# Embedding tower with a compressed interaction network: the first two chunks' pair loads dealt over both DMA queues, and the MLP context's three products folded into one contraction

**Profile.** The page is one execution under the profiler, slowest core; times in us unless marked ns, Lnnn a source line. Parts: engine busy times, 40 slices in busy tenths (PEclk is TensorE's granted clock), DMA queues, the critical chain, the costliest instruction groups (busy, mean ns, idle before and its releaser), DMA issues.

```text
span 2408.4 us, 32379 instructions
## 1 busy us (share of the span) xinstructions
PE 2343.9 (97%) x7936; PEld 1499.0 (62%) x7936; DVE 2253.5 (94%) x2241; ACT 1305.4 (54%) x1534; POOL 2001.8 (83%) x1284
## 2 busy tenths in 40 slices
PE   2899999999999999999999999999999999999999
PEld 1566666666666666666666666666666666666655
DVE  3799999999999999999999999999999999999973
ACT  2455555555555555555555555555555555555542
POOL 5888898898888889889888888988888888898630
PEclk9999999999999999999999999999999999999999
DMA  7977887787787788778778778877877887887610
GB/s 196 229 189 201 220 214 186 211 232 179 207 229 199 193 217 213 187 211 235 178 207 226 199 194 217 225 179 211 231 182 203 226 204 191 214 225 182 197 57 1
DMA packets 403715, 475.43 MB, mean 197 GB/s; under 512 B 171409, under 2 KB 180625, under 8 KB 403425
## 3 DMA queue, kind: packets, MB, share of 16 engines
q1 hardware_dynamic: 304055, 310.13, 52.8%
q10 hardware_dynamic: 79163, 159.95, 21.6%
q0 software_dynamic: 20480, 5.15, 1.8%
HBM read 465.41 MB, written 9.71 MB: 197 GB/s over the span
## 4 chain that ended last, share of the span: by engine, by line
PE 95%; POOL 2%; DMA 2%; issue 1%; SPq 0%; ACT 0%; DVE 0%; ACTq 0%; POOLq 0%
PE z L718 92%; POOL rows L515 1%; DMA xb<-x_rows 1%; POOL low L546 1%; DMA rows<-table,index 0%; PE x L813 0%; PE z L832 0%; PE prod_dve L813 0%; PE z L834 0%; PE z L791 0%; PE z L837 0%; SPq L426 0%; DMA x_rows<-rows 0%; PE x L814 0%; PE x L815 0%
## 5 line engine op out<-in xcount | busy, mean ns | idle before, releaser
L546 POOL TENSOR_TENSOR low<-prod_pool,high 128x1024 fp32r<-128x1024 f32 (+1 forms) x576 | 1379.4, 2395 | 206.8 <-ACT high L886 200.1
L718 PE MATMUL z<-prod_whole,w_whole 128*128 128x512 f32 (+2 forms) x2432 | 1130.5, 594 | 42.2 <-DVE prod_whole L601 42.2
L718 PE MATMUL z<-high,w_high 128*128 128x512 f32 (+1 forms) x1792 | 864.4, 482 | 17.9 <-ACT high L886 13.7
L886 ACT ACTIVATE high<-prod_pool 128x1024 fp32r<-128x1024 f32 (+1 forms) x576 | 611.0, 1061 | 407.5 <-DVE prod_pool L601 234.5
L718 PEld LDWEIGHTS z<-prod_whole,w_whole 128*128 128x128 f32 (+2 forms) x2432 | 461.8, 190 | 426.9 <-issue 365.6
L718 PE MATMUL z<-high,w_low 128*128 128x512 f32 (+1 forms) x1792 | 708.4, 395 | 0.0
L515 POOL DMA_INDIRECT rows<-table,index x640 | 611.1, 955 | 116.0 <-issue 102.2
L601 DVE TENSOR_TENSOR prod_pool<-xh,x 128x1024 f32<-128x1024 f32 x512 | 622.8, 1216 | 36.4 <-ACT x L864 33.3
L601 DVE TENSOR_TENSOR prod_whole<-xh,x 128x1024 f32<-128x1024 f32 (+1 forms) x576 | 615.6, 1096 | 6.1
L886 ACT ACTIVATE high<-prod_dve 128x1024 fp32r<-128x1024 f32 (+2 forms) x384 | 338.8, 882 | 481.6 <-DVE prod_dve L601 319.3
L718 PE MATMUL z<-low,w_high 128*128 128x512 f32 (+1 forms) x1664 | 554.4, 427 | 0.6 <-POOL low L546 0.6
(11 more groups left out here) (59 smaller groups left out, 405.2 us busy)
## 6 DMA issues: line engine op xcount, KB each, us to landing
xh<-x_rows SPq DMA_DIRECT2D x63, 2560.0 KB, 17.7
xh<-x_rows ACTq DMA_DIRECT2D x63, 2432.0 KB, 19.2
xb<-x_rows SPq DMA_DIRECT2D x128, 546.0 KB
xb<-x_rows SPq DMA_DIRECT2D x63, 468.0 KB
xa<-x_rows SPq DMA_DIRECT2D x191, 78.0 KB
rows<-table,index POOLq DMA_INDIRECT x640
xh<-x_rows SPq DMA_DIRECT2D x65, 128.0 KB, 20.5
x_rows<-rows SPq DMA_DIRECT2D x256, 20.0 KB
```

The lines of the kernel that those rows point to most:

```text
L546: pool.tensor_tensor(low[0:g.rows, g.split_slot, 0:n, :], prod_pool[0:g.rows, g.slot, 0:n, :], high[0:g.rows, g.split_slot, 0:n, :].bitcas ...
L718: return pe.matmul(z[stage][:, :], weights[0:g.rows, table[stage, g.tiles[i]], :], src[0:g.rows, i, :], start=g.begins_layer and first, st ...
L886: act.activation(high[0:g.rows, g.split_slot, 0:n, :], src[0:g.rows, 0:n, :], ACT.Copy).then_inc(high_ready, 1)
```

**Timings so far.**

| | us |
|---|---|
| time, median of 3 runs (lowest to highest) | 2412.33 (2410.93 to 2412.48) |
| the profiled execution's own time | 2410.21 |
| its span | 2408.4 |
| PE busy | 2343.9 (97%) |
| VectorE (DVE) busy | 2253.5 (94%) |
| GpSimd (POOL) busy | 2001.8 (83%) |
| ScalarE (ACT) busy | 1305.4 (54%) |

**Reference program.**

```python
# B = 2048 examples, 39 fields, D = 16, all float32
e = stack([tbl_f[ids[:, f]] for f in range(39)], axis=1)        # (B, 39, 16)
x0 = xk = e
for idx, (W, b) in enumerate(3 layers):                         # W: 39 x fields of xk x 128
    z = relu(einsum('bhd,bkd,hks->bsd', x0, xk, W) + b)
    if idx != 2:
        xk = z[:, :64]; direct.append(z[:, 64:])
    else:
        direct.append(z)
f = concatenate(direct, axis=1).sum(-1)                         # (B, 256)
h = concatenate([f, dense_ctx], axis=1)                         # (B, 272): 16 columns of context
h = maximum(h @ W_top1 + b_top1, 0)                             # 512
h = maximum(h @ W_top2 + b_top2, 0)                             # 256
y = h @ W_top3
```

**Modification.** Chunk 0's and chunk 1's pairs are cut into four parts, two asked for by SyncE (shift 0, and the first four tiles of shift 1) and two by ScalarE (the rest of shift 1, and shift 2). For chunk 1 ScalarE asks for its two parts after the second split group of layer 1, and for the odd fields, which it asked for there before, after the sixth. From chunk 2 on SyncE asks for all parts, now seven transfers in place of six. In the MLP the context's rows are written three times into a 128-row operand, at partitions 0, 32 and 64, zeros elsewhere, and so are its weights; VectorE turns the weights at 32 and the inputs at 64 into low parts in place. One matmul of 128 rows then gives the sum of the three products.

```diff
@@ -64,8 +64,16 @@
 
 
 LAST_OUT_AFTER, XA_AFTER, FIRST_OUT_AFTER = 5, 4, 5
+
+PAIR_PARTS = [(0, 0, T0), (1, 0, 4), (1, 4, T0), (2, 0, (SHIFTS - 2 + JT - 1) // JT)]
+BY_SP = 2
+X0_LOADS = JT + len(PAIR_PARTS)
 T1, T2 = 512, 256
 CTX = 16
+
+
+CTX_LOW_WEIGHTS, CTX_LOWS = 32, 64
+CTX_ROWS = 128
 MB = 512
 MSTEPS = B // MB
 
@@ -241,8 +249,8 @@
         n1, n2 = T1 // 128, T2 // 128
         wt1_sb = flat[:, 0:2 * T1].rearrange("p (i n) -> p i n", n=T1)
         wt2_sb = flat[:, 1024:1024 + n1 * T2].rearrange("p (i n) -> p i n", n=T2)
-        wt1c_sb = flat[0:CTX, 2048:2048 + T1]
-        ctx_sb = flat[0:CTX, 2560:2560 + B]
+        wt1c_sb = flat[0:CTX_ROWS, 2048:2048 + T1]
+        ctx_sb = flat[0:CTX_ROWS, 2560:2560 + B]
         feats = flat[:, 4608:4608 + 2 * B].rearrange("p (i b) -> p i b", b=B)
         h1 = xh[1][:, 0:n1, :]
         h2 = xh[1][:, n1:n1 + n2, :]
@@ -264,10 +272,10 @@
             w = weights[:, :, :].rearrange("p t s -> p (t s)")
             x = products[:, :, :, :].rearrange("p s i n -> p (s i) n")
             return {"wt1": w[:, 0:2 * T1].rearrange("p (i n) -> p i n", n=T1),
-                    "wt1c": w[0:CTX, 2 * T1:3 * T1],
+                    "wt1c": w[0:CTX_ROWS, 2 * T1:3 * T1],
                     "wt2": w[:, 3 * T1:3 * T1 + n1 * T2].rearrange("p (i n) -> p i n", n=T2),
                     "feats": [x[:, 0:2, :], x[:, 2:4, :]],
-                    "ctx": [w[0:CTX, CTX_AT:CTX_AT + MB], w[0:CTX, CTX_AT + MB:CTX_AT + 2 * MB]],
+                    "ctx": [w[0:CTX_ROWS, CTX_AT + m * MB:CTX_AT + (m + 1) * MB] for m in range(2)],
                     "h1": x[:, 4:4 + n1, :]}
 
 
@@ -383,16 +391,16 @@
         def load_second_fields(engine, part):
             load_fields(engine, Chunk(0, 0), part, second_fields_loaded, SECOND, HALF_TILE)
 
-        def load_pairs(engine, c, shifts):
+        def load_pairs(engine, c, parts):
             of = rows_of(c)
-            for jj in shifts:
-                n = (SHIFTS - jj + JT - 1) // JT
+            step = of.ap[0][0]
+            for jj, first, end in parts:
                 at = slice(jj * F, (jj + 1) * F)
-                engine.dma_start(xa[at, :], of[0:F, :]).then_inc(x0_loaded, 16)
-                step = of.ap[0][0]
-                shifted = bass.AP(tensor=of.tensor, offset=of.offset + jj * step,
-                                  ap=[[step, F], [JT * step, n], [1, CN]])
-                engine.dma_start(xb[at, 0:n, :], shifted).then_inc(x0_loaded, 16)
+                if first == 0:
+                    engine.dma_start(xa[at, :], of[0:F, :]).then_inc(x0_loaded, 16)
+                shifted = bass.AP(tensor=of.tensor, offset=of.offset + (jj + JT * first) * step,
+                                  ap=[[step, F], [JT * step, end - first], [1, CN]])
+                engine.dma_start(xb[at, first:end, :], shifted).then_inc(x0_loaded, 16)
 
         firsts = [g for stage in range(3) for g in PLAN[stage, 0]]
         N_GROUPS = len(firsts)
@@ -445,7 +453,7 @@
                 if not c.known or c.n >= 1:
 
                     wait_made(sp, 0, c - 1)
-                load_pairs(sp, c, range(2 if c.known and c.n == 0 else JT))
+                load_pairs(sp, c, PAIR_PARTS[:BY_SP] if c.known and c.n < 2 else PAIR_PARTS)
                 if not c.known or c.n >= 2:
 
                     wait_made(sp, 2, c - 2)
@@ -631,7 +639,7 @@
 
             def layer0(c):
 
-                dve.wait_ge(x0_loaded, (c.n + 1) * 2 * JT * 16)
+                dve.wait_ge(x0_loaded, (c.n + 1) * X0_LOADS * 16)
                 dve.wait_ge(xa_copied, c.n + 1)
                 products(0, c, xb, xa_ps)
 
@@ -677,14 +685,21 @@
             def mlp_low_part(i):
                 name, src = mlp_weights[i]
                 dve.wait_ge(mlp_high, i + 1)
-                dve.tensor_tensor(lo[name], src, hi[name].bitcast(f32),
-                                  ALU.subtract).then_inc(mlp_low, 1)
+                rounded, into = hi[name], lo[name]
+                if name == "wt1c":
+                    rows = slice(CTX_LOW_WEIGHTS, CTX_LOW_WEIGHTS + CTX)
+                    src, rounded = src[rows], rounded[rows]
+                    into = rounded
+                dve.tensor_tensor(into, src, rounded.bitcast(f32), ALU.subtract).then_inc(mlp_low, 1)
 
             def inputs_low_parts(m):
                 for i, (name, src) in enumerate(mlp_inputs(m)):
                     dve.wait_ge(inputs_high, 2 * m + i + 1)
-                    dve.tensor_tensor(lo[name][m % 2], src, hi[name][m % 2].bitcast(f32),
-                                      ALU.subtract).then_inc(inputs_low, 1)
+                    rounded, into = hi[name][m % 2], lo[name][m % 2]
+                    if name == "ctx":
+                        src, rounded = src[CTX_LOWS:CTX_LOWS + CTX], rounded[CTX_LOWS:CTX_LOWS + CTX]
+                        into = rounded
+                    dve.tensor_tensor(into, src, rounded.bitcast(f32), ALU.subtract).then_inc(inputs_low, 1)
 
             for i in range(FIRST_LAYER):
                 mlp_low_part(i)
@@ -807,12 +822,11 @@
                     ks = [((hi["wt1"][:, i, js], lo["wt1"][:, i, js]),
                            (hi["feats"][m % 2][:, i, :], lo["feats"][m % 2][:, i, :]))
                           for i in range(2)]
-                    ks.append(((hi["wt1c"][:, js], lo["wt1c"][:, js]),
-                               (hi["ctx"][m % 2], lo["ctx"][m % 2])))
                     for i, ((wh, wl), (xhi, xlo)) in enumerate(ks):
                         pe.matmul(z_h1[j], wh, xhi, start=i == 0, stop=False)
                         pe.matmul(z_h1[j], wl, xhi, start=False, stop=False)
-                        mm = pe.matmul(z_h1[j], wh, xlo, start=False, stop=i == 2)
+                        pe.matmul(z_h1[j], wh, xlo, start=False, stop=False)
+                    mm = pe.matmul(z_h1[j], hi["wt1c"][:, js], hi["ctx"][m % 2], start=False, stop=True)
                     mm.then_inc(hidden1_done, 1)
                 if m:
                     third_layer(m - 1)
@@ -871,7 +885,7 @@
 
             def copy_xa(c):
 
-                act.wait_ge(x0_loaded, (c.n + 1) * 2 * JT * 16)
+                act.wait_ge(x0_loaded, (c.n + 1) * X0_LOADS * 16)
                 if not (c.known and c.n == 0):
                     wait_made(act, 0, c - 1)
                 act.activation(xa_ps[0:JT * F, :], xa[:, :], ACT.Copy).then_inc(xa_copied, 1)
@@ -898,6 +912,12 @@
                 name, src = mlp_weights[i]
                 act.activation(hi[name], src, ACT.Copy).then_inc(mlp_high, 1)
 
+            def load_second_pairs():
+
+                act.wait_ge(stored[1], 16 * STORES)
+                wait_made(act, 0, Chunk(0, 0))
+                load_pairs(act, Chunk(1, 1), PAIR_PARTS[BY_SP:])
+
             def load_odd_fields(c):
 
                 act.wait_ge(stored[c.p], 8 * STORES * (c.n - c.p) + 16 * STORES)
@@ -913,13 +933,16 @@
                 begun = c.known and c.n == 0
                 during1 = {}
                 if begun:
-                    during1[1] = lambda: load_odd_fields(c + 1)
+                    during1[1] = load_second_pairs
                 elif not final:
                     load_odd_fields(c + 1)
                 if not begun:
                     during1[LAST_OUT_AFTER] = lambda: layer_out(2, c - 1)
                 if not final:
                     during1[XA_AFTER] = lambda: copy_xa(c + 1)
+                if begun:
+
+                    during1[XA_AFTER + 1] = lambda: load_odd_fields(c + 1)
                 round_stage(1, c, during1)
                 if not final:
                     round_stage(0, c + 1)
@@ -943,7 +966,7 @@
             act.wait_ge(cols_loaded, 16)
 
             act.wait_ge(stored[0], 16 * STORES)
-            load_pairs(act, Chunk(0, 0), range(2, JT))
+            load_pairs(act, Chunk(0, 0), PAIR_PARTS[BY_SP:])
             load_first_fields(act, 1)
             load_second_fields(act, 1)
             copy_xa(Chunk(0, 0))
@@ -1036,15 +1059,22 @@
     begins = np.zeros(FG * GATHERS, a["ids"].dtype)
     begins[:F] = np.cumsum([0] + [len(t) for t in tables[:-1]])
     row_base = np.repeat(begins.reshape(FG, GATHERS), CB, axis=0)
+    def stacked(rows):
+
+        out = np.zeros((CTX_ROWS, rows.shape[1]), rows.dtype)
+        for at in (0, CTX_LOW_WEIGHTS, CTX_LOWS):
+            out[at:at + CTX] = rows
+        return out
+
     arrays = {
         "table": np.concatenate(tables),
         "ids": np.ascontiguousarray(ids),
         "row_base": row_base,
-        "ctx_t": np.ascontiguousarray(a["dense_ctx"].T),
+        "ctx_t": stacked(a["dense_ctx"].T),
         "staged": np.concatenate([w0a, by_fields(a["L0_rec_w1"][:, :, turned]),
                                   by_fields(a["L0_rec_w2"]), w0b], axis=1),
         "wt1": by_128(np.concatenate([wt1[H:2 * H], wt1[0:H], wt1[2 * H:4 * H]])),
-        "wt1c": np.ascontiguousarray(wt1[4 * H:]),
+        "wt1c": stacked(wt1[4 * H:]),
         "wt2": by_128(a["W_top2"]),
```

**After the run.** The edit hardly moved the run time (-0.3%).

| | before | after |
|---|---|---|
| time, median (lowest to highest) | 2409.97 us (2409.11 to 2412.48) | 2402.85 us (2401.53 to 2405.45) |
| the profiled execution's span | 2408.4 us | 2400.6 us |
| PE busy | 2343.9 us | 2331.3 us |
| GpSimd busy | 2001.8 us | 2001.7 us |

The ratio is 0.997, interval 0.9959 to 0.9981: 7.1 us faster, where 22 us were forecast. In what follows, the odd fields are the half of a chunk's `xh` that ScalarE asks for (2,432 KB).

What follows compares the result with a forecast made beforehand. The prediction took PE to bound the chunks between and the MLP, so savings at both ends reach the end: 13.6 + 8.5 = 22.1 us, 2412.3 to about 2390 us, 8 times in 10 between 2384 and 2397.

Steps and rivals of the forecast that it cites:

- The fold of the MLP's context products: In the MLP, seven full-height matmuls replace nine per j, saving about 0.85 us each; sixteen j save 13.6 us.
- No new limit in the MLP: In the MLP, neither ScalarE nor VectorE should take over; larger context loads are asked for 2294 us, needed about 2314 us.
- Chunk 0's pairs land 2.8 us earlier: At the start, the longer queue carries 19% less, so the 24.4 to 40.7 us stretch shrinks by about 2.8 us.
- Chunk 1's pairs, with the odd fields behind them, land near 65 us: At chunk 1, pairs split 1,014 and 780 KB land near 65 us; the copy had waited until 74.79 us.
- The start is worth 8.5 us: At chunks 0 and 1, PE could gain 2.8 + 9.1 us; GpSimd lets through 2.8 + 6.5; 8.5 us taken.
- The way to slower that I named: Chunk 1's odd fields, some 12 us later, miss stage 1 and delay ScalarE's roundings, costing over 22 us; slower given 0.01.

Runs made afterwards that it cites:

- The start alone: The full change with the MLP put back to that of before, keeping the dealt-out pair loads and later odd fields of chunk 1: 2416.19 us, ratio 1.0025 to before.

**Why the prediction was wrong.**

The forecast was 2390 us, 22 us faster; the change was 7 us faster. Main cause: chunk 1's odd fields (the half of its `xh` that ScalarE asks for, 2,432 KB), held back until the copy of its xa at 69 us. With their request alone put back to about 52 us, and all else of the change kept, the kernel took 2389.75 us, against 2402.85 us for the change as made. Their delay costs 13.1 us.

- **The fold of the MLP's context products: right.** It was priced at 13.6 us, from sixteen blocks that go from 2.48 us to about 1.63 us. The fold alone took 2395.97 us against 2410.01 us, 14.0 us less, and a block took 1.62 us. Of the 0.86 us, two matmuls fewer make 0.46 us (2 x 0.23), and about 0.40 us lay in the changes of height. I had put the slow steps only where the height changes; the trace has them at the second matmul behind a change too: 0.32 us from 128 rows to 16, 0.34 us to the second of 16, 0.23 us to the third, 0.32 us back to 128, 0.34 us to the second of 128, then 0.23 us. The Trainium skill (TensorE: Matmul & The Clock Gate, "Why this matters for your kernels") says that a single matmul of 32 rows takes as long as one of 128; the trace agrees for the third of 16 rows (0.23 us), and not for the steps behind a change.
- **No new limit in the MLP: right.** The context's load grew from 128 to 1,024 KB and landed 7.6 us after its request in place of 5.3 us; in the first layer PE had no new wait.
- **Chunk 0's pairs land 2.8 us earlier: nearly right.** From their first request to the copy of xa it took 40.69 - 24.18 = 16.5 us before and 37.35 - 23.21 = 14.1 us after, 2.4 us less. My 19% of the 16.3 us would have been 3.1 us, not 2.8.
- **Chunk 1's pairs, with the odd fields behind them, land near 65 us: too early for the change as made.** The copy ran at 68.88 us, 5.9 us earlier than before and not 9.8. With the odd fields asked for early it ran at 65.74 us. From the pairs' first request to the copy it took 21.6 us before, 17.0 us after (18.1 and 17.4 us in two other kernels with the odd fields held back), and 15.3 us with the odd fields beside them. I had taken it that a load kept out of the way speeds the one in front; here it did not.
- **The start is worth 8.5 us, the step that failed.** I carried the gain at 76 us to the end because the chunks behind it are bound by PE. The later request for the odd fields I weighed only against the stage that reads them, layer 1 of chunk 1, and that stage never waited. What waited was what stands behind them: they shared the engines with chunk 2's stores (75 to 93 us: 2.39 MB on ScalarE's queue, 0.83 MB before). The rows were stored at 93.3 us, 1.7 us later than before, though the storing had begun 2.6 us earlier; with the odd fields asked for at 52 us they were stored by 82.9 us. Of those 10.5 us, 6.6 us are a longer storing (20.1 against 13.6 us), and 4.0 us came ahead of it: the last gather, started at 65.6 us in both, was in at 73.3 us in place of 69.3. At 65.6 us the odd fields had not been asked for in the change as made, so their bytes do not explain all of the 4.0 us; the engines already moved less then (197 GB/s from 64 to 66 us, 292 with the odd fields asked for at 52 us), and why stays open. When chunk 2's rows were stored, its own odd fields could start too, since layer 2 of chunk 0, running ahead, had freed their buffer; chunk 2's pairs came at 116.9 us and PE stood for 10.24 us. That the chunks behind are bound by PE was right, and carried the loss as it would have carried the gain: the copy of xa ran 5.7 us behind that of the kernel before at chunk 3 and still at the last chunk. The start alone, with the MLP of before, took 2416.19 us against 2410.01: a loss of 6.2 us where a gain of 8.5 us was summed.
- **What the start would be worth without the held-back load:** 2395.97 - 2389.75 = 6.2 us, so even then 8.5 us was too much, by about a third (each median is of four executions, which spread over 1.7 and 3.1 us). The dealing of the pairs gives 6.2 us, the delay takes 13.1 us, the fold gives 14.0 us. These are differences between the same four medians, so they must make 7.1 us; the start measured alone is the check, and 14.0 - 6.2 = 7.8 us stands beside 7.1.
- **The way to slower that I named** had the right load and the wrong victim. I put it at over 22 us or nothing and gave it 1 in 100; a cost of the middle size was missing from the range.

The 13.1 us can be followed in the waits: 10.24 us at chunk 2 and 7.69 - 4.32 = 3.4 us at chunk 1 make 13.6 us. The clock adds to the long wait: from 118 to 126 us, behind the 10.24 us, the granted clock was 0.71 and 21 matmuls ran, where 29 ran at 1.00 with the request early; matmuls stood 0.43 us apart at 1.2 GHz and 0.23 us at 2.4 GHz. The Trainium skill (the same page, "Wait — 56ns, not 53.3ns?") has 426.7 and 215.7 ns between starts of 512 columns at the two levels; the trace agrees at the lower one, and shows 0.23 us at the higher. Between these two traces the copies of xa lie 14.4 us apart from chunk 3 on, about 1.2 us of it from gathers that ended sooner in one execution (chunk 0's pairs were asked for at 22.05 and 23.21 us).

That the collision of chunk 2's pairs with its odd fields was itself the root was the other candidate. With those odd fields moved behind chunk 2's copy of xa, the pairs landed at 107.3 us and the wait there fell to 1.17 us, but a wait of 10.67 us appeared at chunk 3 and the time rose to 2408.35 us. With chunk 1's odd fields asked for early, chunk 2's stores were done at 82.9 us, its odd fields followed its pairs by 7.8 us, and neither wait was there. So the collision is how the lateness comes out, not where it comes from. That the delay costs 13.1 us is shown by the run; the path through the stores and the collision is read from the traces.

**What to carry to other kernels.**

A load that is put off does not vanish: its bytes move into the time of what is asked for next, so price a delay by the next chunk's stores and loads, not only by the first reader of the load itself. Ask also whether the load in front runs faster for it. Where a stage comes to run ahead, its freed buffers release transfers sooner, and these can then meet a load that used to have the engines to itself.

**What the runs showed of the hardware that was not expected.**

- In one stretch, one queue with work used all the engines' time and moved half of what two did in another kernel: 200 GB/s at a share of 102.8% with SyncE's queue beside the gathers (66 to 68 us, the odd fields held back), 391 GB/s at 51.4% and 51.9% with both (the same stretch, the odd fields asked for at 52 us). At 70 to 74 us, with the held-back odd fields just asked for, SyncE's queue still moved 0.74 MB at 93.7%. The Trainium skill (DMA: Bandwidth & Descriptors, "Issuing engines are not separate DMA queues") says that requests of all engines end on the same 16 DMA engines and interleave, so a second issuer saves only the time of issuing. The shares agree that they interleave, and here the second queue's 0.39 MB did not lower the first's 0.39 MB. That the second queue itself brought the rate is not shown: before the MLP SyncE's queue alone moved 2.13 MB in 6 us, 355 GB/s, at 99.4% (2294 to 2300 us of the kernel with the fold alone), with larger packets.
- Nor do two filled queues always give this. In the kernel before, from 66 to 68 us, with chunk 1's pairs still under way on SyncE's queue and its odd fields on ScalarE's, 0.20 and 0.24 MB moved, 219 GB/s. From 70 to 74 us it was 197 GB/s with the same two loads. The packets were of about 2 KB in all these stretches but the MLP's. What makes them last twice as long in one stretch as in another was not tried; it stays open.
- A load asked for at 69.05 us by ScalarE, with SyncE's queue full, had moved at most 0.10 MB on ScalarE's queue by 75 us.
